# A column of four of seven groups fetched row by row in two sweeps, and three columns of the last stage

## The diff under test

Of each seven groups, the four whose number leaves 0, 2, 4 or 6 when divided by 7 have their last column fetched by hand (51 groups of a sweep). The registers of a group's first quarter are loaded at the end of the preceding step, ahead of its waits; those of a second quarter in the same step right before its rows. In the last stage three of the seven columns of the last chunk (3 x 128 rows of sums) are fetched into a buffer of their own, 192 rows on ScalarE and 192 on SyncE, the latter in parts of 16 rows ahead of each wait for an output chunk. The index rows for it are turned on PE at the start of the relation sweep. The index columns of the helped groups are copied in four strided copies instead of one. The diff, cut to its core:

```diff
@@ -210,16 +212,16 @@
 
     LAST = GC - 1
 
-    def every(n, first):
-
-        return {g: h for h, g in enumerate(range(first, NG - 1, n))}
-
-    def helped_columns(ap, place):
-
-        at = [natural(g, LAST) for g in place]
-        return ap[:, at[0]:at[-1] + 1:at[1] - at[0]]
-
-    helped_b = every(2, 7)
+    ROUND, HELPED = 7, 4
+    helped_b = {g: h for h, g in enumerate(g for g in range(7, NG - 1) if g % ROUND % 2 == 0)}
+
+
+    def helped_columns(ap, places, i):
+
+        groups = [g for g in helped_b if g % ROUND == 2 * i]
+        at, first = natural(groups[0], LAST), helped_b[groups[0]]
+        n, step = len(groups), ROUND * GS
+        return places[:, first:first + HELPED * (n - 1) + 1:HELPED], ap[:, at:at + step * (n - 1) + 1:step]
 
     class Helped:
 
@@ -235,20 +237,29 @@
         def all_by_pool(self, slot):
             return self.by_pool[max(g for g in range(NG) if g % self.NS == slot)]
 
-        def fetch(self, e, regs, g, p0, n):
-
-            if g not in self.place:
-                return
-            h, s = self.place[g], g % self.NS
-            e.wait_ge(*self.stored[s].at(16 * (g // self.NS)))
-            e.wait_ge(*self.summed.at(g - self.NS + 2))
-            for p in range(p0, p0 + n, len(regs)):
-                m = min(len(regs), p0 + n - p)
-                e.load(regs[0:m], self.index[h:h + 1, p:p + m])
-                for i in range(m):
-                    row = e.snap(regs[i])
-                    e.dma_start(self.rows[p + i:p + i + 1, s, LAST, 0:self.W], self.table[bass.ds(row, 1), :]
-                                ).then_inc(self.fetched[h % 3].sem, 16)
+        def quarters(self, g):
+
+            return [(i, p) for i, p in ((g + 1, 0), (g, P // 4)) if i in self.place]
+
+        def load(self, e, regs, g, p):
+
+            h = self.place[g]
+            e.load(regs, self.index[h:h + 1, p:p + len(regs)])
+
+        def fetch(self, e, regs, g, p0):
+
+            for n, (i, p) in enumerate(self.quarters(g)):
+                s = i % self.NS
+                if n:
+                    self.load(e, regs, i, p0 + p)
+                e.wait_ge(*self.stored[s].at(16 * (i // self.NS)))
+                e.wait_ge(*self.summed.at(i - self.NS + 2))
+                for k, reg in enumerate(regs):
+                    row, at = e.snap(reg), p0 + p + k
+                    e.dma_start(self.rows[at:at + 1, s, LAST, 0:self.W], self.table[bass.ds(row, 1), :]
+                                ).then_inc(self.fetched[self.place[i] % 3].sem, 16)
+            for i, p in self.quarters(g + 1)[0:1]:
+                self.load(e, regs, i, p0 + p)
 
         def wait(self, e, g):
             if g in self.place:
@@ -1194,8 +1207,7 @@
                 e.dma_start(sum_rows(L.sums, g), rows[:, g % NS, :, :].rearrange("p (t k) w -> p t (k w)", t=GS)
                             ).then_inc(stored[g % NS].sem, 16)
                 if L.AE:
-                    helped.fetch(e, regs_sync, g + 4, 0, P // 4)
-                    helped.fetch(e, regs_sync, g + 3, P // 4, P // 4)
+                    helped.fetch(e, regs_sync, g + 3, 0)
             for s in range(NS):
                 e.wait_ge(*stored[s].at(16 * turns(NG, NS, s)))
             crossing.q_row(e)
@@ -1224,8 +1236,7 @@
                 if L.AE:
                     e.activation(R[:, :, L.A0:L.W].rearrange("p (t k) h -> p t k h", t=GS),
                                  group_columns_of_heads(edge_logit[:, :, :], g), ACT.Copy).then_inc(terms_copied.sem, 1)
-                    helped.fetch(e, regs_scalar, g + 3, P // 2, P // 4)
-                    helped.fetch(e, regs_scalar, g + 2, 3 * P // 4, P // 4)
+                    helped.fetch(e, regs_scalar, g + 2, P // 2)
             crossing.scalar(e)
 
         def vector(e):
@@ -2152,10 +2164,11 @@
                     e.wait_ge(*summed.at(g - 1))
                 e.activation(ps[:, 4 + g % 2, 0:GC].rearrange("p (t k) -> p t k", t=GS), group_columns(keep[:, :], g), ACT.Copy
                              ).then_inc(keep_copied.sem, 1)
-                helped.fetch(e, regs_scalar, g + 2, P // 2, P // 4)
-                helped.fetch(e, regs_scalar, g + 1, 3 * P // 4, P // 4)
+                helped.fetch(e, regs_scalar, g + 1, P // 2)
 
         def tensor(e):
+            e.wait_ge(*sum_floated.at(1))
+            e.transpose(ps[0:BY_HAND, 2, 0:P], sum_f[:, :], ident[:, :]).then_inc(sum_turned.sem, 1)
             e.wait_ge(*self_loaded.at(32))
             for i, j0 in enumerate(own_blocks):
                 if i >= 2:
@@ -2222,11 +2238,41 @@
         out_ready = sem("out_ready")
         out_stored = [sem_of(f"out_stored{i}", 16 * turns(NK, 3, i)) for i in range(3)]
 
+        last = sb("last_sums", [P, JB, D])
+        last_fetched = sem_of("edges_first_half", 16 * (JB - BY_HAND))
+        hand_fetched = sem_of("own_loaded0", 16 * P * BY_HAND)
+        assert BY_HAND == 3
+
+        def rows_of(k):
+            return sums.buf[:, k % 3, :, :] if k < NK - 1 else last[:, :, :]
+
+        def hand_load(e, regs, c, p):
+
+            e.load(regs, helped_sum[c:c + 1, p:p + len(regs)])
+
+        def hand_rows(e, regs, c, p):
+
+            for i, reg in enumerate(regs):
+                row = e.snap(reg)
+                e.dma_start(last[p + i:p + i + 1, JB - BY_HAND + c, :], sums_rel[bass.ds(row, 1), :]
+                            ).then_inc(hand_fetched.sem, 16)
+
         def gpsimd(e):
-            for k in range(NK):
+            for k in range(NK - 1):
                 if k >= 3:
                     e.wait_ge(*out_stored[k % 3].at(16 * (k // 3)))
                 sums.p_fetch(e, k)
+            for b in range(JB - BY_HAND):
+                j = (NK - 1) * JB + b
+                e.indirect_dma_start(out=last[:, b, :], out_offset=None, in_=sums_rel,
+                                     in_offset=bass.IndirectOffsetOnAxis(ap=sum_row[:, j:j + 1], axis=0)
+                                     ).then_inc(last_fetched.sem, 16)
+
+        def scalar(e):
+            for c, first, end in ((0, 0, P), (2, P // 2, P)):
+                for p in range(first, end, len(regs_scalar)):
+                    hand_load(e, regs_scalar, c, p)
+                    hand_rows(e, regs_scalar, c, p)
 
         def vector(e):
             def then(i):
@@ -2238,8 +2284,12 @@
             t = then(e.tensor_copy(inv_near, inv_deg[:, :]))
             e.wait_ge(*step.at(t))
             for k in range(NK):
-                r = sums.buf[:, k % 3, :, :]
-                sums.wait(e, k)
+                r = rows_of(k)
+                if k < NK - 1:
+                    sums.wait(e, k)
+                else:
+                    e.wait_ge(*last_fetched.at(16 * (JB - BY_HAND)))
+                    e.wait_ge(*hand_fetched.at(16 * P * BY_HAND))
                 if k >= 1:
                     e.wait_ge(*out_ready.at(k))
                 t = then(e.tensor_tensor(mean, r, bc(inv_near[:, span(k)].unsqueeze(2), [P, JB, D]), ALU.mult))
@@ -2249,14 +2299,22 @@
                 e.scalar_tensor_tensor(r, mean, 0.0, chunk(x, k), ALU.max, ALU.add).then_inc(out_ready.sem, 1)
 
         def sync(e):
+            n = len(regs_sync)
+            mine = [(1, p) for p in range(0, P, n)] + [(2, p) for p in range(0, P // 2, n)]
             for k in range(NK):
+                if k % 2 == 0 and k // 2 < len(mine):
+                    c, p = mine[k // 2]
+                    hand_load(e, regs_sync, c, p)
+                if k // 2 < len(mine):
+                    half = k % 2 * n // 2
+                    hand_rows(e, regs_sync[half:half + n // 2], c, p + half)
                 e.wait_ge(*out_ready.at(k + 1))
-                e.dma_start(chunk(io["out"].rearrange("(p j) d -> p j d", j=NJ), k), sums.buf[:, k % 3, :, :]
+                e.dma_start(chunk(io["out"].rearrange("(p j) d -> p j d", j=NJ), k), rows_of(k)
                             ).then_inc(out_stored[k % 3].sem, 16)
             for i in range(3):
                 e.wait_ge(*out_stored[i].at(16 * ((NK - i + 2) // 3)))
 
-        return Programs(sync, nothing, gpsimd, vector, nothing)
+        return Programs(sync, scalar, gpsimd, vector, nothing)
 
     with ctx:
         with ExitStack() as local:
```

More of the change, by code:

```diff
@@ L79, in build @@
     NH = len(HALVES)
+    BY_HAND = 3
     def dram(name, shape, dt=F32):
@@ L146, in build @@
     helped_rel = sb_kept("helped_rel", [P, P], I32)
+    helped_sum = sb_kept("helped_sum", [BY_HAND, P], I32)
     sum_row = sb_kept("sum_row", [P, NJ], I32)
@@ L642, in edge_places @@
                 e.wait_ge(*step.at(step.n))
-                e.tensor_copy(helped_f[:, 0, 0:len(helped_b)], helped_columns(tmp_e, helped_b)).then_inc(helped_floated.sem, 1)
+                for i in range(HELPED):
+                    e.tensor_copy(*helped_columns(tmp_e, helped_f[:, 0, :], i)).then_inc(helped_floated.sem, 1)
                 e.wait_ge(*zero_stored.at(N_ZERO))
@@ L651, in edge_places @@
                 then(e.tensor_copy(rel_row[:, :], tmp_e[:, :]))
```

(10 more changed lines are left out.)

## The program it belongs to

```python
h = jnp.maximum(_layernorm(x, axis=-1), 0.0)
h_rel = jnp.einsum('nd,rdo->rno', h, W_rel)       # 8 relations
agg = segment_sum(h_rel[edge_type, src], dst, n)  # 200,000 rows of 128
out = h @ W_self_w.T + W_self_b + agg / deg
x = x + relu(out)
```

## Baseline

| | before |
|---|---|
| median of 3 runs | 9814.01 us (9801.0 to 9820.21) |
| profiled execution: time / span | 9792.79 us / 9787.0 us |
| POOL busy | 4996.3 us (51%) |
| DVE busy | 3404.5 us (35%) |
| ACT busy | 1018.8 us (10%) |
| PE busy | 628.2 us (6%) |
| granted PE clock, mean | 0.527 |
| gathers: sweep a, L1158 | x1568, idle before them 703.5 us |
| gathers: sweep b, L1158 | x1523, idle before them 1659.4 us |
| gathers: relation sweep, L2122 | x1523, idle before them 1619.0 us |
| chain that ended last: SPq / issue / DVE / POOL | 37% / 32% / 15% / 2% |
| last stage: its first gather starts | 9655.73 us |

### Its profile

One profiled execution on the slowest core, in us unless ns is written; L12 is line 12 of the kernel. 1 busy time (PEld: TensorE's weight loads), 2 busy tenths in 40 slices (PEclk: granted clock), 3 DMA queues, 4 the chain that ended last, 5 costly groups with the idle time before them and its releaser, 6 DMA issues.

```text
span 9787.0 us, 57439 instructions
## 1 busy us (share of the span) xinstructions
PE 628.2 (6%) x2404; PEld 430.3 (4%) x2404; DVE 3404.5 (35%) x6218; ACT 1018.8 (10%) x3079; POOL 4996.3 (51%) x5251
## 2 busy tenths in 40 slices
PE   1100000000240000000000000670000000000000
PEld 1100000000140000000000000330000000000000
DVE  5555555555563322222222223761111111111113
ACT  1222222222120000000000000550000000000000
POOL 5666666666456444444444443326444444444445
PEclk6555555555565555555555555795555555555555
DMA  4456666666533222222222222452222222222222
GB/s 152 141 180 186 195 197 190 189 200 196 164 100 87 72 70 72 69 70 71 68 73 69 73 69 81 162 185 66 66 64 66 66 66 67 67 64 68 67 67 96
DMA packets 344912, 1045.33 MB, mean 107 GB/s; under 512 B 111530, under 2 KB 139565, under 8 KB 306595
## 3 DMA queue, kind: packets, MB, share of 16 engines
q1 hardware_dynamic: 157746, 670.54, 19.1%
q0 software_dynamic: 172192, 365.19, 14.8%
q10 hardware_dynamic: 14544, 5.93, 0.2%
HBM read 527.27 MB, written 513.96 MB: 106 GB/s over the span
## 4 chain that ended last, share of the span: by engine, by line
SPq 37%; issue 32%; DVE 15%; another core or an unknown queue 8%; PE 3%; ACT 2%; POOL 2%; ACTq 1%; DMA 1%; DVEq 0%; POOLq 0%
SPq L250 22%; SPq L249 7%; SPq L247 7%; DVE ps L1281 2%; DVE ps L1256 2%; DVE edge_rows L1286 2%; POOL node_sums L1387 1%; PE ps L2041 1%; DVE edge_rows L1264 1%; ACT edge_rows L1220 1%; DVE feat_prod L1343 1%; DVE edge_logit L1356 1%; DVE fine L592 1%; ACTq L250 1%
## 5 line engine op out<-in xcount | busy, mean ns | idle before, releaser
L1158 POOL DMA_INDIRECT edge_rows<-table_b,src_i x1523 | 1441.0, 946 | 1659.4 <-DMA sums_b<-edge_rows 1177.7
L2122 POOL DMA_INDIRECT edge_rows<-table_rel,rel_row x1523 | 1440.7, 946 | 1619.0 <-DMA sums_rel<-edge_rows 1139.9
L1158 POOL DMA_INDIRECT edge_rows<-table_a,src_i x1568 | 1483.4, 946 | 703.5 <-issue 485.3
L2206 DVE TENSOR_TENSOR edge_rows<-edge_rows,ps 128x1024 f32<-128x1024 f32 x195 | 237.9, 1220 | 2327.5 <-DMA edge_rows<-table_rel 2246.5
L1286 DVE TENSOR_TENSOR edge_rows<-edge_rows,ps 128x1032 f32<-128x1032 f32 (+1 forms) x390 | 484.2, 1242 | 958.7 <-remote 674.8
L1350 DVE TENSOR_TENSOR edge_rows<-edge_rows,ps 128x2112 f32<-128x2112 f32 (+1 forms) x99 | 230.8, 2332 | 1017.5 <-ACT ps L1223 979.2
L1220 ACT ACTIVATE edge_rows<-edge_rows,weight_decay 128x129 f32<-128x129 f32 x1560 | 493.9, 392 | 220.3 <-issue 219.9
L1281 DVE TENSOR_TENSOR ps<-edge_rows,ps 128x1032 f32<-128x1032 f32 (+1 forms) x390 | 485.6, 1245 | 10.7 <-remote 3.9
L1316 DVE TENSOR_TENSOR z<-edge_rows,dst_logit 128x16 f32<-128x16 f32 (+2 forms) x198 | 40.1, 202 | 1194.5 <-DMA edge_rows<-table_b 1180.5
L1223 ACT ACTIVATE ps<-weight_decay 128x128 f32<-128x128 f32 (+1 forms) x99 | 27.7, 280 | 3053.4 <-DVE weight_decay L1337 1572.9
L2153 ACT ACTIVATE ps<-keep 128x16 f32<-128x16 f32 x98 | 19.6, 201 | 3032.0 <-issue 1542.0
(11 more groups left out here) (295 smaller groups left out, 3194.8 us busy)
## 6 DMA issues: line engine op xcount, KB each, us to landing
sums_a<-edge_rows SPq DMA_DIRECT2D x98, 2064.0 KB
sums_b<-edge_rows SPq DMA_DIRECT2D x98, 1120.0 KB, 4.2
edge_rows<-in_ea SPq DMA_DIRECT2D x98, 1024.0 KB
sums_rel<-edge_rows SPq DMA_DIRECT2D x98, 1024.0 KB, 3.9
table_rel<-rel SPq DMA_DIRECT2D x98, 512.0 KB
edge_rows<-table_b SPq DMA_DIRECT2D x2880, 0.5 KB
edge_rows<-table_b ACTq DMA_DIRECT2D x2880, 0.5 KB
edge_rows<-table_rel ACTq DMA_DIRECT2D x2880, 0.5 KB
```

What stands on the lines that cost most here:

```text
L1158: e.indirect_dma_start(out=rows[:, s, i, 0:L.W], out_offset=None, in_=L.table, in_offset=bass.IndirectOffsetOnAxis(ap=src[:, at:at + 1], a ...
L2122: e.indirect_dma_start(out=rows[:, s, i, :], out_offset=None, in_=table_rel, in_offset=bass.IndirectOffsetOnAxis(ap=rel_row[:, at:at + 1], ...
```

## Timing with the edit

Run time went up by 3.7%.

| | before | after |
|---|---|---|
| median | 9807.51 us (8 runs) | 10168.62 us (10162.83 to 10190.28, 8 runs) |
| profiled execution's span | 9787.0 us | 10174.3 us |

The change makes the kernel slower: the ratio after to before is 1.037 (95% interval 1.0358 to 1.0383), +361 us. The two profiled executions lie 387 us apart, as the one before was quicker than its median and the one after slower.

A forecast was written before the change was run, and what follows sets the result against it. The prediction took SyncE's queue to bound both helped sweeps and gathers to bound the last stage before the change. It summed 9814 + 405 (added groups) + 65 (last stage) = 10284 us, predicting 10280 us, between 10100 and 10450.

The forecast's parts named there:

- SyncE's queue paces the sweeps, GpSimd waits for it.: In both helped sweeps SyncE's queue sets the pace: 32 us for a group, while its 16 gathers take some 19.7 us.
- A row costs 0.42 us when GpSimd is still and about 1.4 us beside gathers.: In the relation sweep: about 18 rows in 7.7 us outside the gathers, some 14 in 19.7 us beside them.
- The added rows go at the quick rate, as GpSimd's working time hardly changes.: In both helped sweeps, the rows of the six added groups were to go out at 0.42 us each.
- Six more groups at 34.7 us less 1 us in two sweeps: +405 us.: Per added group: 64 rows of 0.42 us and two 3.90 us loads, less about 1 us for the gather not made.
- Loading ahead of the wait hides nothing.: In the sweeps, loading registers before the wait instead of after it saves nothing, as SyncE does not wait there.
- The way to a faster kernel that the prediction named: Register loads come to overlap the gathers, saving 2.7 us in each of 204 quarters: about 9730 us; chance of faster 0.09.
- The last stage costs 65 us.: In the last stage, 192 rows and six loads per queue outlast 95 gathers: about +65 us where three gathers save 4.

## Afterwards

### Why the prediction was right in direction and too high in size

The main cause: the rows fetched by hand, issued one by one by SyncE and ScalarE, set the pace of both sweeps, and the change adds more of them. With all of them taken out of the sweeps the kernel took 7933.0 us instead of 9718.37; with 51 groups by hand in each sweep instead of 45, both with the register loads in their new place and the last stage as before, it took 353 us more (10046.24 us against 9692.8 us).

Direction and range held (10168.62 us in 10100 to 10450), and the forecast rise of 470 us was too large by 109. Of these 109 us, 52 lie in the added rows, 26 in the place of the loads and 14 in the last stage, and 17 are open. Point by point:

- *SyncE's queue paces the sweeps, GpSimd waits for it.* Right, and shown: GpSimd worked 10 us less in each sweep after and idled 137 and 223 us more. With half of the gathers left out the kernel fell to 8044.67 us, but GpSimd still waited 12.4 to 13.5 us a group for stores.
- *A row costs 0.42 us when GpSimd is still and about 1.4 us beside gathers.* Both held. The quick rate is 0.40 us, and over all rows issued while gathers run the mean is 1.25 us in the relation sweep before and 1.32 us in sweep b. Some four in ten of them are quick; the delayed ones take 1.82 us in the relation sweep. It is no constant: 0.80 us with half the gathers left out, and 3.7 us at a sweep's opening, where gathers run without a pause.
- *The added rows go at the quick rate, as GpSimd's working time hardly changes.* Right: with 51 groups instead of 45 SyncE issues 384 rows more in the relation sweep and 341 more quick ones, and the time of the delayed rows rises by 8 us.
- *Six more groups at 34.7 us less 1 us in two sweeps: +405 us.* The term was mis-sized: measured +353 us, 29.5 us a group. Its register load was put at 3.90 us, as seen right behind a store; in the new place it takes 2.17 us in the median. Two loads for each of twelve groups make 42 of the 52 us. Which groups were added does not matter: with 45 groups, 22 of them direct neighbours, the kernel took 9653.34 us, no more than with 45 spaced evenly (9692.8 us).
- *Loading ahead of the wait hides nothing.* The step failed in size: with the loads moved and nothing else, the kernel took 26 us less (0.997, 0.996 to 0.998), not the same. It hides no wait, as SyncE has none there. A load is 1.6 to 1.9 us shorter when it does not stand right behind a store, and nearly all of this is lost again, by estimate more than half of it on the rows that stand there now; the rest is open. The way to a faster kernel that the prediction named, 2.7 us saved in each quarter, did not come: 26 us in 180 quarters.
- *The last stage costs 65 us.* With the changed last stage alone in the kernel before, the time rose by 51 us (1.005); in the traces of the whole change the stage takes 183.3 us instead of 131.3. The mechanism was the stated one, rows on both queues outlasting the gathers, with the output stores behind SyncE's rows and GpSimd waiting 45.2 us for them. The six loads of a queue were mis-sized here too: they take 13 to 14 us, not 23. Some 120 of a queue's 192 rows go at the quick rate where 107 were reckoned, presumably because GpSimd stands still in its waits.

The three parts measured alone are the place of the loads (-26 us), six more groups in each sweep (+353 us) and the last stage (+51 us). They make 378 us where the whole change brought 361 us. The difference of 17 us is about what the interval of the last stage's measurement is wide to one side, and the kernel before itself took 0.9% less when the parts were measured.

Of the Trainium skill, "DMA: Bandwidth & Descriptors", section "Latency and other measured facts", puts a floor of about 600 ns under one tensor_load. The kernel before agrees: the shortest of its 360 loads took 0.70 us. The kernel after does not throughout: five of its 420 records last 13 to 108 ns, and whether these are whole loads is open. A load of 32 registers costs 2.2 us in the median, and 3.7 to 4.1 us behind a store.

### What to carry to other kernels

Before work is moved off an engine, read what ends its idle time: in the kernel before GpSimd waited over 1100 us a sweep for stores, so the gathers taken from it gave nothing. A helper queue that issues one transfer for each row is an engine of its own with a price per row, and this price has to be taken both beside the work that it is to relieve and alone (here 0.4 us alone, 1.3 us on average beside gathers). And the test that settles such a case is to take the help away altogether: it showed 18%, where going from 45 to 51 helped groups only moved the time by under 4%. Shares between none and 45 were not tried.

### What the runs showed that was not expected

- Thirty-two row transfers on ScalarE's queue took 12.80 us with GpSimd still and 119.75 us under gathers without a pause, a factor of nine. It is not the transfers alone: register moves between the rows, which transfer nothing, stretch as well. What GpSimd's gathers share with the queues of SyncE and ScalarE was not isolated. Here is one move of a row number (line 249, kernel before) in the delayed stretch and one right behind it (start us, us, what):

```profile
8043.28 0.69 SPq L249
...
8045.05 0.04 SPq L249
```

- In a doubled step of neighbouring groups GpSimd stops for 30 us and ScalarE's rows in it run through quickly; 45 groups by hand, 22 of them in such pairs, were 0.5% faster than 45 spaced evenly (0.9924 against 0.997 of before).
- With half of the gathers left out and the rows kept the kernel took 8044.67 us, more than with all gathers and no rows (7933.0 us).
- Without rows by hand the mean gather took 1021 and 1049 ns, 75 and 103 ns more than the 946 ns beside them. That is still 18% less for the whole kernel.
- A load of 32 registers took 3.7 to 4.1 us right behind a store of a megabyte and 2.2 us ahead of it. Moving it there made sweep b 58 us shorter and the relation sweep 24 us longer.
